# B and C of the scan's tail: from transposes through PSUM to row tiles copied over the channels by DMA

## The edit

B and C are computed feature-major, as 32 rows (16 of B, 16 of C) of 4 x 256 tokens, by two matmuls in place of eight. ScalarE writes them to a tile `rows`, once for each of the four window lengths, so that each state's window is contiguous. 32 DMAs on the sync engine's queue, 16 for B and then 16 for C, copy each state's row to all 128 partitions: B straight into `fv`, C into a new tile `fc`. The transposes, the nine evictions of C and their double buffer are gone. `scan_inputs` reads B from SBUF in place, and `weight_C` works on one whole class at a time. To make room, `tex` and `tre` share memory with `fa` and `fs`, and some semaphores of the router's choice are merged into one counter.

```diff
-            act.copy(tbc[:, :, :].rearrange("p t n -> p (t n)"), bank[:, 4, 0:TB * 2 * N]).then_inc(t_bc, 1)
+            for w in WINDOWS:
+                act.copy(rows[:, rows_at[w]:rows_at[w] + B * w].rearrange("p (b w) -> p b w", b=B),
+                         banks[0:2 * N, 4 * 512:4 * 512 + B * TAIL]
+                         .rearrange("p (b w) -> p b w", b=B)[:, :, TAIL - w:TAIL]).then_inc(t_bc, 1)
...
-            for q in range(TB):
-                mm = pe.matmul(bank[:, 4, 2 * N * q:2 * N * (q + 1)], txT[:, q, :], wx[:, R:R + 2 * N],
+            for k in range(2):
+                mm = pe.matmul(bank[0:2 * N, 4 + k, :], wx[:, R:R + 2 * N],
+                               txT[:, TB // 2 * k:TB // 2 * (k + 1), :].rearrange("p t q -> p (t q)"),
                                start=True, stop=True)
...
+            def over_partitions(dst, column, landed):
+
+                for c, (k0, ns, w) in enumerate(CLASSES):
+                    for n in range(ns):
+                        row = column + k0 + n
+                        at = B * w * n
+                        sp.dma_start(flat(dst, c)[:, at:at + B * w],
+                                     rows[row:row + 1, rows_at[w]:rows_at[w] + B * w]
+                                     .unsqueeze(1).to_broadcast([1, P, B * w])).then_inc(landed[c], 16)
+
+            sp.wait_ge(t_bc, len(WINDOWS))
+            over_partitions(fv, 0, B_in)
+            over_partitions(fc, N, C_in)
...
-                dve.wait_ge(t_B, c + 1)
-                dve.tensor_tensor(wide(fv, c), psum_class(c).rearrange("p (n b w) -> p n b w", n=ns, b=B),
+                dve.wait_ge(B_in[c], 16 * ns)
+                dve.tensor_tensor(wide(fv, c), wide(fv, c),
                                   tw[:, :, TAIL - w:TAIL].unsqueeze(1).to_broadcast([P, ns, B, w]),
                                   ALU.mult).then_inc(t_v, 1)
...
-            def weight_C(q):
-
-                c, i = CHUNKS[q]
+            def weight_C(c):
+
                 pool.wait_ge(t_s, c + 1)
-                pool.wait_ge(t_cs, q + 1)
-                v = chunk(fs, c, i)
-                pool.tensor_tensor(v, v, cs[:, q % 2, 0:v.shape[1]], ALU.mult).then_inc(t_cw, 1)
+                pool.wait_ge(C_in[c], 16 * CLASSES[c][1])
+                pool.tensor_tensor(flat(fs, c), flat(fs, c), flat(fc, c), ALU.mult).then_inc(t_cw, 1)
```

More of the change, by code:

```diff
@@ L21 @@
 LEAST = 1e-18
-CLASSES = [(0, 1, 256, 2), (1, 2, 128, 4), (15, 1, 32, 6), (3, 4, 64, 2), (7, 8, 32, 4)]
+CLASSES = [(0, 1, 256), (1, 2, 128), (15, 1, 32), (3, 4, 64), (7, 8, 32)]
 SCANS = (0, 3, 1, 2, 4)
 TAIL = 256
-ROWS = 512
 MANY_DECAYS, MANY_WEIGHTS = (4,), (3, 4)
@@ L57, in build @@
     offs, total = [], 0
-    for _, ns, w, _ in CLASSES:
+    for _, ns, w in CLASSES:
         offs.append(total)
         total += ns * B * w
-    CHUNKS = [(c, i) for c, (_, ns, w, _) in enumerate(CLASSES) for i in range(-(-ns * B * w // ROWS))]
-    assert len(CHUNKS) == 9 and U == 8
+    WINDOWS = sorted({w for _, _, w in CLASSES}, reverse=True)
+    rows_at, rows_total = {}, 0
+    for w in WINDOWS:
+        rows_at[w] = rows_total
+        rows_total += B * w
+    assert U == 8
     ctx = ExitStack()
@@ L116, in build @@
         tab = sb("tab", [P, B, TAIL])
-        tex = sb("tex", [P, B, TAIL])
-        tre = sb("tre", [P, B, TAIL])
         tdl = sb("tdl", [P, B, SEG])
@@ L121, in build @@
         tw = sb("tw", [P, B, TAIL])
-        tbc = sb("tbc", [P, TB, 2 * N])
+        rows = sb("rows", [2 * N, rows_total])
         gprod = sb("gprod", [P, N, B])
@@ L128, in build @@
         fs = sb("fs", [P, total])
-        cs = sb("cs", [P, 2, ROWS])
+        fc = sb("fc", [P, total])
         fv = sb("fv", [P, total])
@@ L177, in build @@
         gw, gd = cut(gt_flat, 2 * L + 2, L), cut(gt_flat, 3 * L + 2, L)
-        gs, gv, gh, gy = cut(fv, 0, L), cut(fv, L, L), cut(fv, 2 * L, L), tiles(cut(fv, 3 * L, L))
+        gs, gv, gh, gy = cut(fs, 0, L), cut(fs, L, L), cut(fs, 2 * L, L), tiles(cut(fs, 3 * L, L))
+        tex = cut(fa, 0, B * TAIL).rearrange("p (b w) -> p b w", b=B)
+        tre = cut(fs, 0, B * TAIL).rearrange("p (b w) -> p b w", b=B)
         gst = sb("gst", [P, T, 6])
@@ L201, in build @@
             sems("t_st t_mv t_ve t_rs t_xn t_tp t_xT t_z t_ab t_ex t_re t_ln t_dl t_su t_w")
-        t_bcp, t_bc, t_gp, t_gm, t_gt, t_g1, t_flag, t_B, t_C, t_v, t_pa, t_ps, t_a, t_a0, t_s, t_h, t_cs, t_cw = \
-            sems("t_bcp t_bc t_gp t_gm t_gt t_g1 t_flag t_B t_C t_v t_pa t_ps t_a t_a0 t_s t_h t_cs t_cw")
+        t_bcp, t_bc, t_gp, t_gm, t_gt, t_g1, t_flag, t_v, t_pa, t_ps, t_a, t_a0, t_s, t_h, t_cw = \
+            sems("t_bcp t_bc t_gp t_gm t_gt t_g1 t_flag t_v t_pa t_ps t_a t_a0 t_s t_h t_cw")
+        B_in = [sem(f"B_in{c}") for c in range(len(CLASSES))]
+        C_in = [sem(f"C_in{c}") for c in range(len(CLASSES))]
         t_zc, t_zd, t_sum, t_yall, t_own = sems("t_zc t_zd t_sum t_yall t_own")
@@ L216, in build @@
             sems("r_p r_lg r_ab r_ex r_ln r_pos r_u r_u1 r_rc r_l1 r_q r_tq r_spq r_sp r_lnsp r_act")
-        r_m1, r_eq1, r_w1, r_p1, r_oh1, r_rest, r_m2, r_eq2, r_w2, r_p2, r_oh2, r_sel = \
-            sems("r_m1 r_eq1 r_w1 r_p1 r_oh1 r_rest r_m2 r_eq2 r_w2 r_p2 r_oh2 r_sel")
+        r_pick = sem("r_pick")
+        PICKS = 12
         r_val, r_hi, r_rem, r_mid, r_cf = sems("r_val r_hi r_rem r_mid r_cf")
@@ L275, in flat @@
         def flat(t, c):
-            _, ns, w, _ = CLASSES[c]
+            _, ns, w = CLASSES[c]
             return t[:, offs[c]:offs[c] + ns * B * w]
         def wide(t, c):
-            _, ns, w, _ = CLASSES[c]
+            _, ns, w = CLASSES[c]
             return flat(t, c).rearrange("p (n b w) -> p n b w", n=ns, b=B)
-        def chunk(t, c, i):
-            v = flat(t, c)
-            return v[:, ROWS * i:min(ROWS * (i + 1), v.shape[1])]
         yT = wide(fv, 0)[:, 0]
         banks = bank[:, :, :].rearrange("p k n -> p (k n)")
-        def psum_class(c):
-            _, ns, w, first = CLASSES[c]
-            return banks[:, 512 * first:512 * first + ns * B * w]
         def two(k):
@@ L410, in times_A @@
             def times_A(dst, src, c, ready):
-                k0, ns, w, _ = CLASSES[c]
+                k0, ns, w = CLASSES[c]
                 pool.tensor_tensor(wide(dst, c), src.unsqueeze(1).to_broadcast([P, ns, B, w]),
@@ L439, in _ @@
             norm1(3)
-            for c, (_, _, w, _) in enumerate(CLASSES):
+            for c, (_, _, w) in enumerate(CLASSES):
                 pool.wait_ge(t_a, c + 1)
                 pool.memset(flat(fa, c)[:, 0::w], 0.0).then_inc(t_a0, 1)
-            def weight_C(q):
-                c, i = CHUNKS[q]
+            def weight_C(c):
                 pool.wait_ge(t_s, c + 1)
-                pool.wait_ge(t_cs, q + 1)
-                v = chunk(fs, c, i)
-                pool.tensor_tensor(v, v, cs[:, q % 2, 0:v.shape[1]], ALU.mult).then_inc(t_cw, 1)
+                pool.wait_ge(C_in[c], 16 * CLASSES[c][1])
+                pool.tensor_tensor(flat(fs, c), flat(fs, c), flat(fc, c), ALU.mult).then_inc(t_cw, 1)
             def weigh(c):
                 pool.wait_ge(t_h, SCANS.index(c) + 1)
-                pool.wait_ge(t_cw, sum(q <= c for q, _ in CHUNKS))
+                pool.wait_ge(t_cw, c + 1)
                 pool.tensor_tensor(flat(fv, c), flat(fv, c), flat(fs, c), ALU.mult).then_inc(t_zc, 1)
@@ L503, in _ @@
             softplus(0)
-            weight_C(0)
             with_bias(6)
@@ L507, in _ @@
             norm2(2)
+            weight_C(0)
+            norm2(3)
             weight_C(1)
-            norm2(3)
-            weight_C(2)
-            weight_C(3)
             norm1(4)
@@ L515, in _ @@
             weigh(0)
-            weight_C(4)
-            weight_C(5)
-            weight_C(6)
+            weight_C(2)
+            weight_C(3)
             norm2(4)
@@ L521, in _ @@
             weigh(1)
-            weight_C(7)
-            weight_C(8)
+            weight_C(4)
             sum_class(1)
@@ L724, in _ @@
             evac1(4)
-            C_out(0)
-            C_out(1)
             evac1(5)
@@ L733, in _ @@
             silu(0, 3)
-            C_out(2)
             silu(0, 4)
-            C_out(3)
             for u in range(1, U):
@@ L741, in _ @@
                     evac2(u + 1)
[L742 to L745, removed]
                 silu(u, 1)
@@ L751, in _ @@
                 gates_out(u)
[L752 to L755, removed]
                 for k in range(2, NK):
                     silu(u, k)
-                if u == 1:
-                    C_out(6)
                 if ahead:
@@ L848, in _ @@
                 pe.wait_ge(s_x1, 2)
-                pe.wait_ge(t_bc, 1)
+                pe.wait_ge(t_bc, len(WINDOWS))
                 with pe.Fori(0, B) as b:
@@ L880, in _ @@
                 pe.wait_ge(g_res, 2 * B)
[L882 to L901, removed]
             def router(u):
@@ L905, in router @@
                 past(pe, r_lg, u // 2)
-                if u >= 2:
```

(32 more changed lines are left out.)

## The program it belongs to

```python
def selective_scan(u, delta, A, B, C, D):
    dA = einsum('bld,dn->bldn', delta, A)
    dB_u = einsum('bld,bld,bln->bldn', delta, u, B)
    dA_shift = concatenate([dA[:, 1:], zeros_like(dA[:, :1])], axis=1)
    dA_cumsum = exp(flip(cumsum(flip(dA_shift, axis=1), axis=1), axis=1))
    xs = cumsum(dB_u * dA_cumsum, axis=1) / (dA_cumsum + 1e-12)
    y = einsum('bldn,bln->bld', xs, C)
    return y + u * D

x_dbl = einsum('bld,de->ble', x, W_x)          # x: [4, 1024, 128], W_x: [128, 64 + 2 * 16]
B = x_dbl[..., 64:80]                          # 16 states
C = x_dbl[..., 80:]
```

## Where the time went without the edit

| | before |
|---|---|
| median of 3 runs | 177.3 us (175.09 to 181.74) |
| profiled execution, its own time | 176.87 us |
| its span | 174.7 us |
| busy: TensorE matmul, VectorE, ScalarE, GpSimd | 146.3, 123.1, 90.4, 85.9 us |
| granted TensorE clock, mean | 0.912 |

### Its profile

One profiled execution on the slowest core, in us unless ns is written; L12 is line 12 of the kernel. 1 busy time (PEld: TensorE's weight loads), 2 busy tenths in 40 slices (PEclk: granted clock), 3 DMA queues, 4 the chain that ended last, 5 costly groups with the idle time before them and its releaser, 6 DMA issues.

```text
span 174.7 us, 2595 instructions
## 1 busy us (share of the span) xinstructions
PE 146.3 (84%) x819; PEld 97.8 (56%) x819; DVE 123.1 (70%) x340; ACT 90.4 (52%) x144; POOL 85.9 (49%) x131
## 2 busy tenths in 40 slices
PE   0589502978994999999999389899999999999993
PEld 0356501867771257945882189349539937638473
DVE  1799998699649799983698999978673374240440
ACT  1343661976747437735934346357268439455220
POOL 8859994393491847595379909771302011000000
PEclk9999995598799558999999997999999699999999
DMA  5883000000000000020002000020200020020202
GB/s 133 246 218 66 10 0 0 9 0 0 4 0 0 0 0 0 4 62 0 0 4 60 0 0 0 0 64 0 57 5 6 0 60 0 0 60 4 60 0 60
DMA packets 12368, 5.21 MB, mean 30 GB/s; under 512 B 3233, under 2 KB 12354, under 8 KB 12354
## 3 DMA queue, kind: packets, MB, share of 16 engines
q1 hardware_dynamic: 11554, 4.88, 10.2%
q10 hardware_dynamic: 800, 0.16, 0.5%
HBM read 2.93 MB, written 2.10 MB: 29 GB/s over the span
## 4 chain that ended last, share of the span: by engine, by line
PE 59%; DVE 23%; POOL 7%; issue 6%; ACT 3%; DVEq 1%; POOLq 0%; ACTq 0%
PE bank L918 21%; PE bank L943 20%; PE bank L927 5%; PE bank L890 5%; DVE xn L1075 4%; DVE gprod L1135 3%; PE bank L910 3%; DVE st L1055 2%; PE bank L781 2%; DVE oh L1232 2%; DVE tsu L1127 1%; POOL fv L457 1%; DVE fv L1224 1%; PE bank L795 1%; POOL trs L360 1%
## 5 line engine op out<-in xcount | busy, mean ns | idle before, releaser
L918 PE MATMUL bank<-xT,w 128*128 128x512 f32 (+1 forms) x80 | 47.3, 681 | 0.0
L943 PE MATMUL bank<-w,gt 128*128 128x128 f32 (+1 forms) x320 | 42.2, 291 | 0.0
L943 PEld LDWEIGHTS bank<-w,gt 128*128 128x128 f32 (+1 forms) x320 | 39.8, 202 | 2.5 <-issue 1.9
L716 ACT ACTIVATE hs<-bank,b 128x512 f32<-128x512 f32 x32 | 21.8, 687 | 25.8 <-PE bank L918 25.5
L1289 DVE TENSOR_TENSOR gt<-hs,bank 128x512 f32<-128x512 f32 x32 | 21.6, 681 | 8.8 <-PE bank L927 6.8
L918 PEld LDWEIGHTS bank<-xT,w 128*128 128x128 f32 (+1 forms) x80 | 12.1, 190 | 8.5 <-issue 7.5
L358 POOL TENSOR_TENSOR rs<-mv,epsv 128x4 f32<-128x4 f32 x14 | 7.1, 504 | 19.7 <-DVE mv L1059 19.5
L1075 DVE TENSOR_SCALAR xn<-ra,mv,rs 128x128 f32<-128x128 f32 x32 | 16.5, 580 | 0.2 <-POOL rs L360 0.2
L564 ACT COPY xT<-bank 128x512 f32<-128x512 f32 x14 | 8.2, 584 | 15.8 <-PE bank L781 15.8
L360 POOL TENSOR_TENSOR rs<-rs,mhalf 128x4 f32<-128x4 f32 x14 | 15.2, 1086 | 1.1
L927 PEld LDWEIGHTS bank<-gT,pick 25*128 25x128 bf16 x32 | 2.9, 92 | 22.8 <-DVE gt L1289 11.8
(11 more groups left out here) (127 smaller groups left out, 230.4 us busy)
## 6 DMA issues: line engine op xcount, KB each, us to landing
xa<-in_L_attn_x SPq DMA_DIRECT2D x16, 128.0 KB, 3.0
out<-yo SPq DMA_DIRECT2D x16, 128.0 KB, 1.9
w<-in_L_ffn_rW SPq DMA_DIRECT2D x1, 256.0 KB, 3.0
w<-in_L_ffn_rW SPq DMA_DIRECT2D x4, 64.0 KB
wout<-in_L_attn_W_out ACTq DMA_DIRECT2D x1, 64.0 KB, 3.1
bout<-in_L_attn_b_out SPq DMA_DIRECT2D x1, 64.0 KB, 3.5
w<-in_L_ffn_sW SPq DMA_DIRECT2D x2, 32.0 KB, 2.9
b<-in_L_ffn_rb SPq DMA_DIRECT2D x4, 0.5 KB, 2.1
```

Of the source, the lines that this page charges most:

```text
L716: act.activation(hs[:, k, :], src, ACT.Silu, bias=b1[:, k:k + 1]).then_inc(f_silu, 1)
L918: pe.matmul(bank[0:m, 2 + j % 2, :], w1[:, P * k:P * k + m], xT2[:, u % 4, :], start=True, stop=True).then_inc(f_up, 1)
L943: mm = pe.matmul(bank[:, down_bank(u, t), P * t:P * t + P], gt[0:rows, u % 2, k, P * t:P * t + P], w2[0:rows, k, :], start=(k == order[0]) ...
```

## Timing with the edit

The kernel now needs 38.0% more time.

| | before | after |
|---|---|---|
| median of 10 runs each, taken together | 178.79 us (175.09 to 183.39) | 242.68 us (242.07 to 243.66) |
| ratio, with its 95% interval | | 1.380 (1.375 to 1.386) |
| span of the profiled execution | 174.7 us | 241.5 us |
| busy: TensorE matmul, VectorE, ScalarE, GpSimd | 146.3, 123.1, 90.4, 85.9 us | 147.5, 125.6, 87.7, 84.7 us |
| granted TensorE clock, mean | 0.912 | 0.774 |

What follows compares the result with a forecast made beforehand. The prediction took the copies from one partition at 28 GB/s as the bound: 77 us for B and another 77 for C from about 22 us, weighing ended at 180, plus 69 behind it, giving 249 us, range 186 to 262.

Steps and rivals of the forecast that it cites:

- TensorE's transposes are the gain: Transposes of B and C on TensorE, 5% of the chain of waits, about 8.7 us, go with nine ScalarE evictions.
- the sum of 249 us: Whole kernel: weighing ending at 180 us plus the 69 us behind it give 249 us.
- way to the other side: Copies at the first loads' 246 GB/s, B and C ready by 42 us, kernel 170 us; faster by over 2%: 0.25.
- the copies can start at about 22 us: Start of the 32 copies: about 22 us, after four evictions of 1,920 columns replace one of 256.
- one partition gives 28 GB/s: Source of the copies: 28 GB/s estimated, the geometric mean of 17 and 47, since all engines read one place.
- the 17 GB/s of one engine's packets: Lower nearest rate for the copies: 4.88 MB in 10.2% of 16 engines' span.
- 47 GB/s of a row from HBM copied to 128 partitions: Upper nearest rate for the copies: 64 KB in 3.5 us against 2.1 us for 0.5 KB.
- four classes of B land near 81 us and the last near 99: B's copies take 77 us; products with the first four classes were done at 42.5 before, the last used at 53.8.
- the last C lands at 176: C's copies take another 77 us behind B's, the last landing at 176 us.
- the weighing ends at 180 and 69 us follow: After the last C, one GpSimd product and the weighing end at 180 us, before at 106; then 69 us.

## Afterwards

### Why the prediction was right

The main cause, shown by the runs: each of the 32 copies read one SBUF partition 128 times, and while one partition was read it gave about 27 GB/s to all 16 DMA engines together. Over all copies, 4.33 MB between 21.5 us, when the first was issued, and 165.3, when the last landed, it was 30.1 GB/s. With nothing changed but the source, 128 partitions in place of one, the same 16,162 packets took 12 us of the engines in place of 117 (the 18 us of the kernel before taken off both), and the kernel 175.57 us in place of 242.68.

Which partitions share the 27 GB/s can be read where one copy gives way to the next and packets of both are under way (B's 16 rows lie on partitions 0 to 15, C's on 16 to 31; they are counted here by partition). Three stretches of the changed kernel, in each the busy us and instructions of TensorE's matmuls and weight loads, VectorE, ScalarE and GpSimd, then the granted clock, the DMA share and GB/s:

```profile
95.00:107.00 12.00, 6.51 (x15) 1.86 (x14) 6.72 (x25) 3.81 (x6) 1.24 (x2) 0.91 0.93 27
108.00:114.00 6.00, 0.00 (x0) 0.00 (x0) 0.00 (x0) 0.00 (x0) 0.00 (x0) 0.50 0.85 25
127.00:133.00 6.00, 6.00 (x35) 3.98 (x34) 0.67 (x3) 2.97 (x4) 0.09 (x1) 0.94 0.76 40
```

From 95 to 107 us row 16 is read, from 108 to 114 rows 16 and 17 side by side, from 127 to 133 row 18 and, beside it, row 31 and then row 19. The two neighbours together get no more than one alone; row 31 comes on top. The packets say the same: packets of 512 bytes took 242 ns (median) where row 7 was read beside row 6, and 27 ns where row 15 was read beside rows 2 and 3. In steps of 1 us, up to 157 us, the rate stays at 25 to 28 GB/s while the rows of one group of four (0 to 3, 4 to 7 and so on) are read, and rises, to about 80 at the most, only where the queue passes into another group. So for these 32 rows it is the group of four that limits, not the single partition, and the overlaps between groups make the 27 a mean of 30.1.

The Trainium skill, page "SBUF — State Buffer", section on the DMA port swizzle, lists 27.6 GB/s measured for a transfer on partitions 0 to 3, which share one port of about 27 GB/s. The trace agrees closely: in the changed kernel the page's slices from 24 to 54 us, in which the first copies run, show 25 to 29 GB/s, and neighbours of one group of four share the rate. What other partitions share it with such a group was not tried; only the 32 rows of one tile were read.

The steps of the prediction, one by one:

- That TensorE's transposes are the gain, about 8.7 us of the chain of waits: this step was mis-sized. (It did not enter the sum of 249 us, only the 170 us of the way to the other side.) With the rows first written to HBM and copied from there, which makes the copies fast, the kernel gains 0.9%, interval -0.2 to 1.9%, and its profiled span is 1.0 us shorter. The two fences below are the kernel before and the kernel with the HBM detour; each has the sums for 31 to 43 and 54 to 90 us (columns as above) and the router's matmuls, the second also the start of the last product with B:

```profile
31.00:43.00 12.00, 10.01 (x73) 9.28 (x74) 10.93 (x31) 9.19 (x15) 7.59 (x13) 0.78 0.01 3
54.00:90.00 36.00, 35.22 (x198) 21.79 (x198) 29.02 (x96) 21.33 (x34) 20.99 (x26) 0.86 0.03 8
...
40.59 1.90 PE L910 MATMUL bank<-rwT,xT 128*128 128x8 f32 x16
```

```profile
31.00:43.00 12.00, 5.21 (x23) 4.50 (x23) 10.93 (x28) 7.82 (x13) 8.49 (x13) 0.50 0.96 209
54.00:90.00 36.00, 31.89 (x157) 18.18 (x155) 31.42 (x96) 18.97 (x29) 22.37 (x24) 0.91 0.03 8
...
41.91 3.42 PE L876 MATMUL bank<-rwT,xT 128*128 128x8 f32 x16
...
53.66 1.22 DVE L1155 TENSOR_TENSOR fv<-fv,tw 128x1024 f32<-128x1024 f32 x1
```

  From 31 to 43 us VectorE is busy 10.93 of 12 us in both: it set the pace, and the transposes ran in its shadow. Without them TensorE is busy 5.21 us in place of 10.01, its granted clock reads 0.50 (1.2 GHz, the lower of its two levels) in place of 0.78 (part of the time at each), and the router's 16 matmuls take 3.42 us in place of 1.90. The last product with B starts at 53.66 in place of 53.81. The time that TensorE was spared there was not on the path, and the lower clock took part of it back. The transposes of which the chain was made came later, from 45 to 91 us; without them VectorE is busy 31.42 of the 36 us from 54 to 90 in place of 29.02, the chain of waits goes through its normalisations and scans there, and the weighing ends at 105.3 in place of 106.0 us.
- That the copies can start at about 22 us: the first was issued at 21.54.
- That one partition gives 28 GB/s, between the 17 GB/s of one engine's packets and the 47 GB/s of a row from HBM copied to 128 partitions: 27 was measured while one row was read, 30.1 over all copies. That all engines draw on one place is what the runs show. The size was luck: neither of the two ends came from a read of one partition, and the 47 was no bound for a row from HBM, where 188 GB/s were measured; they happened to lie on either side.
- That four classes of B land near 81 us and the last near 99: their products started at 80.78 and 94.81. That the last C lands at 176: 165.3, about 11 us early, since copies from different groups of partitions overlapped.
- That the weighing ends at 180 and 69 us follow: it ended at 170.4, and 71.1 us followed.
- The strongest way to the other side, copies at the rate of the first loads and 170 us: with the source spread, or in HBM, the copies do run at 184 to 188 GB/s and everything lies ready by 47 us, but the kernel then takes 175.6 us, not 170, for the reason in the first point.

Against the span of 241.5 us the sum of 249 was 7.5 us too long: 9.6 too much up to the end of the weighing, for the copies, and 2.1 too little behind it.

### What to carry to other kernels

Before a broadcast over partitions is left to DMA, look at how many partitions the source has and whether they are neighbours: here one partition, or two of one group of four, fed 16 engines at 27 GB/s, and copies of the same sizes from 128 partitions, or of a row parked in HBM, came at 184 to 188. Whether ordering the rows so that successive copies read different groups would help was not tried. Look also at what stands in the queue behind it and which in-order engine waits for it: with B's copies fast, slow copies of C cost 8 us (183.77 against 175.57), but behind slow copies of B 26 us (242.68 against 216.3). And an engine that leads the chain of waits by share is not worth its share in a stretch where another engine is busy all the time; here 10.4 us less TensorE work (146.3 to 135.9 us busy) brought a span 1.0 us shorter.

### What the runs showed of the hardware that was not expected

Right behind the run-time branch (the general path is skipped there) TensorE and VectorE stood still for 9 us in the changed kernel, with nothing in the profile that they waited for. The first fence is the changed kernel, the second the one that reads 128 partitions; both are pieces of the timeline, with the idle time ahead of each in brackets:

```profile
38.59 0.27 PE L913 MATMUL bank<-ident,rw 8*128 8x8 f32 x1 [8.76 <-issue]
...
39.48 0.87 DVE L990 BATCH_NORM_STATS2 st<-ra 128x6 f32<-128x128 f32 x4 [8.95 <-issue]
```

```profile
31.75 0.87 DVE L989 BATCH_NORM_STATS2 st<-ra 128x6 f32<-128x128 f32 x4 [1.17 <-issue]
```

VectorE's gap was 8.91 us with B alone read from one row, and 1.17 us in the kernel before and where B came from 128 partitions, also where C then came from one row. So it belongs to slow copies in flight at that moment. The profile's list of queues has two that carry instructions, and their packets came late: with all copies reading 128 partitions four of them run from 31.4 to 33.9 us, right behind the branch; the trace of the changed kernel has none from 16 to 58 us, and four from 58.3 to 60.9. But the two engines went on some 19 us before these, so they did not end the gap, and what did stays open. It cost little here, since B's first class landed only at 43 us.
